# Splitting a resident-table lookup into an early and a late part in a recommendation tower

### What is the reference?

```python
e = jnp.stack([tbl_0[ids[:, 0]], ..., tbl_25[ids[:, 25]]], axis=1)
combined = jnp.concatenate((dense[:, None, :], e), axis=1)           # 512 x 27 x 128
interactions = jnp.einsum('bfd,bgd->bfg', combined, combined)
iu, ju = jnp.triu_indices(27, k=1)
z = jnp.concatenate((dense, interactions[:, iu, ju]), axis=1)
h = jnp.concatenate([z, dense], axis=1)                              # 512 x 607
h = jnp.maximum(h @ W_top1 + b_top1, 0.0)                            # 512
h = jnp.maximum(h @ W_top2 + b_top2, 0.0)                            # 256
y = h @ W_top3
```

### What was edited?

Only the first six resident tables are looked up ahead of tile 0, for all 512 samples. The other four are gathered for tile 0 (20 gathers in place of 16) and looked up for the other three tiles (384 samples) behind the layers of tile 0; VectorE makes the first three of their 18 masks, and splits the first pair, ahead of tile 0's products. The last pair's rows are packed for tile 1 straight from PSUM. The ids of the resident tables come as 16-bit integers in two loads and are compared with a column of row numbers, where they were 32-bit, loaded in five and converted by ScalarE to offset 16-bit floats that were compared with a constant. The early tables are loaded a pair at a time, and the weights (padded, 3,584 columns) in one load. For tiles 2 and 3 the packing of the known rows moves behind the copies of the transposed pairs.

```diff
-RESIDENT = 10
+EARLY, LATE = 6, 4
+RESIDENT = EARLY + LATE
...
+GROUPS = [[(f, 4, 1 + RESIDENT + f) for f in (0, 4, 8, 12)] + [(GATHERED, LATE, 1 + EARLY)]] + [
+    [(f, n, 1 + RESIDENT + f) for f, n in ((0, 4), (4, 4), (8, 4), (12, 3), (15, 1))]] * (TILES - 1)
+NG = 5
 T_BANKS = 3
+COLUMNS = [sum(n for _, n, _ in groups) for groups in GROUPS]
...
...
 RAW_PAIRS = 3
...
+EARLY_GROUPS = {0: [0], 1: [1, 2], 2: [3, 4]}
+MASKS_AHEAD = 3
 WARM_UP = 9
...
-        look_bank = [half_bank[0], half_bank[1], bank[0], bank[1]]
-        NL = len(look_bank)
+        look_banks = [half_bank, l1_bank, half_bank, half_bank, l1_bank]
...
+        def samples(b):
+            return slice(0 if b < EARLY_PAIRS else P, BATCH)
+        def looked(r):
+            n = BATCH - samples(r // 2).start
+            return look_banks[r // 2][r % 2][:, 0:n]
+        def made(step, b):
+            return mask[:, step % MASKS, :, samples(b)]
...
+        def pack_looked(r):
+            return (slots(1 + r, 1), looked(r)[:, 0:P].rearrange("d (f q j) -> d q j f", f=1, q=QUADS))
+        def keep_looked(r):
+            return known[:, 1 + r, samples(r // 2)], looked(r)
...
         def _(sp):
...
+            sp.dma_start(ids_h[:, 0:2, :], first_ids.partition_broadcast(P)).then_inc(s_first_ids, 16)
+            for b in range(EARLY_PAIRS):
+                n = 2 * n_rows[2 * b] * D
+                sp.dma_start(table[:, b, 0:n], early[b]).then_inc(s_table[b], 16)
+                if b == 0:
+                    sp.dma_start(ids_h[:, 2:, :], other_ids.partition_broadcast(P)).then_inc(s_other_ids, 16)
+            sp.dma_start(known[:, 0, :], dense_t).then_inc(s_dense, 16)
+            sp.dma_start(w_sb[:], weights).then_inc(s_w, 16)
+            for r in range(EARLY, RESIDENT):
+                sp.wait_ge(s_low, 2 * (r // 2 - RAW_PAIRS) + 2)
+                sp.dma_start(raw(r), late[r - EARLY].rearrange("(p k) d -> p (k d)", p=P)
+                             ).then_inc(s_table[r // 2], 16)
...
+                if t == 0:
+                    pe.wait_ge(s_known, EARLY)
+                else:
+                    pe.wait_ge(s_known_dve, t)
...
-                else:
-                    pe.wait_ge(s_known, RESIDENT)
...
+                if t == 1:
+                    pe.wait_ge(s_keep_act, 1)
+                    pe.wait_ge(s_keep_dve, 1)
...
                 mm.then_inc(s_l3, 1)
                 if not last:
                     turn(t + 1, 4)
+                    if t == 0:
+                        for b in range(EARLY_PAIRS, len(PAIRS)):
+                            look_up(b)
                     ready(t + 1)
             pe.wait_ge(s_ident, 1)
             keep_busy(WARM_UP)
-            for b in range(len(PAIRS)):
+            for b in range(EARLY_PAIRS):
+                if b == 2:
+                    pe.wait_ge(s_known, 2)
                 look_up(b)
                 for g in EARLY_GROUPS[b]:
                     turn(0, g)
...
+            def make_mask(b, k):
+                step = first_step[b] + k
+                if k == 0:
+                    dve.wait_ge(s_first_ids if b == 0 else s_other_ids, 16)
+                if step >= MASKS:
+                    dve.wait_ge(s_used, step - MASKS + 1)
+                row = row_id[n_rows[2 * b]] + k
+                nc.vector.tensor_scalar(made(step, b), ids_h[:, 2 * b:2 * b + 2, samples(b)],
+                                        col_sb[:, row:row + 1], None, ALU.is_equal).then_inc(s_mask, 1)
...
+            def lower_part(r):
+                b = r // 2
+                if b >= SPLIT_PAIRS:
+                    dve.wait_ge(s_used, first_step[b - SPLIT_PAIRS + 1])
+                dve.wait_ge(s_high, r + 1)
+                nc.vector.tensor_tensor(split(low, r), raw(r), split(high, r).bitcast(F32),
+                                        ALU.subtract).then_inc(s_low, 1)
...
-            for b, rs in enumerate(PAIRS):
-                if b >= SPLIT_PAIRS:
-                    dve.wait_ge(s_used, first_step[b - SPLIT_PAIRS + 1])
-                for k in range(n_rows[rs[0]]):
-                    step = first_step[b] + k
-                    if k == 0:
-                        dve.wait_ge(s_idh, b + 1)
-                    if step >= MASKS:
-                        dve.wait_ge(s_used, step - MASKS + 1)
-                    nc.vector.tensor_scalar(mask[:, step % MASKS], ids_h[:, b], float(k), None,
-                                            ALU.is_equal).then_inc(s_mask, 1)
+            for b in range(EARLY_PAIRS):
+                for k in range(n_rows[2 * b]):
+                    make_mask(b, k)
                     if k in (0, 1):
-                        r = rs[k]
-                        dve.wait_ge(s_high, r + 1)
-                        nc.vector.tensor_tensor(split(low, r), raw(r), split(high, r).bitcast(F32),
-                                                ALU.subtract).then_inc(s_low, 1)
-            dve.wait_ge(s_w1d, 16)
-            nc.vector.tensor_tensor(w1_sum[:], w1d_sb[:, 0, :], w1d_sb[:, 1, :], ALU.add).then_inc(s_w1sum, 1)
+                        lower_part(2 * b + k)
+            dve.wait_ge(s_w, 16)
+            nc.vector.tensor_tensor(w1_sum[:], w_sb[:, W1D:W1D + HID1], w_sb[:, W1D + HID1:W1D + 2 * HID1],
+                                    ALU.add).then_inc(s_w1sum, 1)
+            ahead = [(b, k) for b in range(EARLY_PAIRS, len(PAIRS)) for k in range(n_rows[2 * b])]
+            for b, k in ahead[:MASKS_AHEAD]:
+                make_mask(b, k)
+                if k in (0, 1):
+                    lower_part(2 * b + k)
...
                 if more:
-                    nc.vector.tensor_copy(*pack_known(t + 1, 0, KNOWN_ON_DVE)).then_inc(s_known_dve, 1)
                     pack_group(t + 1, 0)
                 dve.wait_ge(s_ptr, t * K_TILES + 3)
                 nc.vector.tensor_copy(pairs[0:K_PAIRS, 2, :], pt_bank[2][0:K_PAIRS, 0:P]).then_inc(s_pair_dve, 1)
+                if 1 <= t and more:
+                    nc.vector.tensor_copy(*pack_known(t + 1, 0, KNOWN_ON_DVE)).then_inc(s_known_dve, 1)
                 dve.wait_ge(s_l1, t * 2 + 2)
...
+                if t == 0:
+                    for b, k in ahead[MASKS_AHEAD:]:
+                        make_mask(b, k)
+                        if b > EARLY_PAIRS and k in (0, 1):
+                            lower_part(2 * b + k)
+                    dve.wait_ge(s_used, first_step[-1])
+                    nc.vector.tensor_copy(*pack_looked(RESIDENT - 2)).then_inc(s_known_dve, 1)
+                    nc.vector.tensor_copy(*keep_looked(RESIDENT - 2)).then_inc(s_keep_dve, 1)
...
         def _(act):
...
+            def upper_parts(b):
+                act.wait_ge(s_table[b], 16 if b < EARLY_PAIRS else 32)
                 if b >= SPLIT_PAIRS:
                     act.wait_ge(s_used, first_step[b - SPLIT_PAIRS + 1])
                 for r in PAIRS[b]:
-                    act.wait_ge(s_table[r], 16)
                     nc.scalar.copy(split(high, r), raw(r)).then_inc(s_high, 1)
...
-            for b in range(len(PAIRS)):
-                split_pair(b)
-                if b >= 1:
-                    keep(b - 1)
-                    for g in EARLY_GROUPS[b - 1]:
-                        pack_group(0, g)
+            upper_parts(0)
+            upper_parts(1)
+            keep(0)
+            upper_parts(2)
+            pack_group(0, 0)
+            keep(1)
+            pack_group(0, 1)
             act.wait_ge(s_dense, 16)
-            act.wait_ge(s_known, RESIDENT - 2)
-            nc.scalar.copy(*pack_known(0, 0, RESIDENT - 1)).then_inc(s_known_dve, 1)
-            keep(len(PAIRS) - 1)
-            act.wait_ge(s_known, RESIDENT)
-            nc.scalar.copy(*pack_known(0, RESIDENT - 1, 2)).then_inc(s_known_act, 1)
-            for g in EARLY_GROUPS[len(PAIRS) - 1]:
-                pack_group(0, g)
+            act.wait_ge(s_known, EARLY - 2)
+            nc.scalar.copy(*pack_known(0, 0, EARLY - 1))
+            upper_parts(3)
+            pack_group(0, 2)
+            keep(2)
+            act.wait_ge(s_known, EARLY)
+            nc.scalar.copy(*pack_known(0, EARLY - 1, 2)).then_inc(s_known_act, 1)
+            pack_group(0, 3)
+            pack_group(0, 4)
+            upper_parts(4)
...
-                if more:
-                    act.wait_ge(s_prod, t + 1)
-                    nc.scalar.copy(*pack_known(t + 1, KNOWN_ON_DVE, 1 + RESIDENT - KNOWN_ON_DVE)
-                                   ).then_inc(s_known_act, 1)
                 for k in (0, 1):
                     act.wait_ge(s_ptr, t * K_TILES + k + 1)
                     nc.scalar.copy(pairs[0:K_PAIRS, k, :], pt_bank[k][0:K_PAIRS, 0:P]
                                    ).then_inc(s_pair_act, 1)
                 if more:
                     pack_group(t + 1, 1)
+                if 1 <= t and more:
+                    nc.scalar.copy(*pack_known(t + 1, KNOWN_ON_DVE, 1 + RESIDENT - KNOWN_ON_DVE)
+                                   ).then_inc(s_known_act, 1)
...
```

(113 more changed lines are left out.)

72 lines of the change are left out of this document (21 added, 51 removed).

### What does the profiler show before the change?

One profiled execution on the slowest core, in us unless ns is written; L12 is line 12 of the kernel. 1 busy time (PEld: TensorE's weight loads), 2 busy tenths in 40 slices (PEclk: granted clock), 3 DMA queues, 4 the chain that ended last, 5 costly groups with the idle time before them and its releaser, 6 DMA issues.

```text
span 122.2 us, 3397 instructions
## 1 busy us (share of the span) xinstructions
PE 95.9 (78%) x1504; PEld 83.2 (68%) x1504; DVE 58.7 (48%) x98; ACT 45.2 (37%) x75; POOL 68.3 (56%) x70
## 2 busy tenths in 40 slices
PE   5802999999999999974499960596993869857993
PEld 5702778888888888853498930585982869657991
DVE  0019989989899999500064420018051361404111
ACT  4055720953918839023027230007521092301221
POOL 2877888888888888778787787878730000000000
PEclk9999999999999999999558997559999999985999
DMA  2999999999972212112121121212110000000000
GB/s 73 180 379 389 391 387 319 248 348 389 398 292 63 56 35 60 47 43 68 44 70 51 43 64 48 68 44 56 51 43 0 0 0 0 0 0 0 0 0 1
DMA packets 5816, 14.52 MB, mean 119 GB/s; under 512 B 1615, under 2 KB 2127, under 8 KB 5807
## 3 DMA queue, kind: packets, MB, share of 16 engines
q1 hardware_dynamic: 3614, 10.19, 24.9%
q0 software_dynamic: 2048, 4.20, 12.4%
q10 hardware_dynamic: 144, 0.01, 0.1%
HBM read 14.39 MB, written 0.00 MB: 118 GB/s over the span
## 4 chain that ended last, share of the span: by engine, by line
PE 53%; issue 18%; DVE 13%; DMA 7%; ACT 6%; SPq 1%; DVEq 0%
PE prod L251 14%; PE bank L271 10%; PE bank L251 8%; PE prod L285 8%; DMA table<-in_tbl 7%; PE prod L348 6%; DVE mask L395 5%; ACT xT L491 4%; PE bank L265 4%; DVE inter_s L412 3%; DVE low L400 2%; PE bank L356 2%; DVE xT L381 1%; PE bank L278 1%; ACT high L460 1%
## 5 line engine op out<-in xcount | busy, mean ns | idle before, releaser
L229 POOL DMA_INDIRECT emb<-in_tbl,ids_sb x64 | 67.6, 1056 | 20.6 <-issue 18.9
L395 DVE TENSOR_SCALAR mask<-ids_h 128x1024 fp32r<-128x1024 f16 x42 | 28.6, 732 | 9.1 <-ACT ids_h L454 7.7
L251 PE MATMUL prod<-mask,high 128*128 128x512 f32 x52 | 22.2, 427 | 5.7 <-ACT high L460 5.7
L285 PE MATMUL prod<-xT 128*27 128x27 f32 x1024 | 13.5, 213 | 13.2 <-issue 10.9
L285 PEld LDWEIGHTS prod<-xT 128*27 128x27 f32 x1024 | 12.4, 125 | 14.8 <-issue 14.3
L251 PE MATMUL prod<-mask,low 128*128 128x512 f32 x52 | 21.7, 418 | 0.0
L412 DVE STREAM_TRANSPOSE inter_s<-prod 128x288 f32<-128x288 f32 (+1 forms) x8 | 4.6, 612 | 29.8 <-PE prod L285 18.1
L251 PEld LDWEIGHTS prod<-mask,high 128*128 128x128 f32 x52 | 10.7, 206 | 8.3 <-issue 6.0
L271 PE MATMUL bank<-pairs,w1p_sb 117*128 117x128 f32 x96 | 11.6, 277 | 2.6 <-ACT pairs L495 2.6
L488 ACT COPY pairs_s<-inter_s 128x117 f32<-128x117 f32 x8 | 2.4, 296 | 29.9 <-DVE inter_s L412 27.3
L271 PEld LDWEIGHTS bank<-pairs,w1p_sb 117*128 117x128 f32 x96 | 11.0, 192 | 3.1 <-issue 3.1
(11 more groups left out here) (39 smaller groups left out, 88.9 us busy)
## 6 DMA issues: line engine op xcount, KB each, us to landing
table<-in_tbl SPq DMA_DIRECT2D x8, 512.0 KB, 10.3
ids_i<-in_resident_ids SPq DMA_DIRECT2D x5, 512.0 KB, 9.4
table<-in_tbl SPq DMA_DIRECT2D x2, 640.0 KB, 12.0
emb<-in_tbl,ids_sb POOLq DMA_INDIRECT x64, 3.2
w1p_sb<-in_w_pairs SPq DMA_DIRECT2D x1, 702.0 KB
w1d_sb<-in_w_dense SPq DMA_DIRECT2D x1, 512.0 KB, 12.6
w_sb<-in_w SPq DMA_DIRECT2D x1, 512.0 KB, 16.6
known<-in_dense_t SPq DMA_DIRECT2D x1, 256.0 KB, 10.7
```

The costliest lines, as they stand in the source:

```text
L229: nc.gpsimd.indirect_dma_start(out=emb[:, t % EMB_TILES, f, :], out_offset=None, in_=gathered[f], in_offset=bass.IndirectOffsetOnAxis(ap=i ...
L251: mm = nc.tensor.matmul(look_bank[r % NL][:, :], split(part, r)[:, k * D:(k + 1) * D], mask[:, step % MASKS, r % 2, :], start=(k == 0 and ...
L285: mm = nc.tensor.matmul(prod[SLOT_PITCH * q:SLOT_PITCH * q + SLOTS, i, 0:SLOTS], x, x, start=True, stop=True)
L395: nc.vector.tensor_scalar(mask[:, step % MASKS], ids_h[:, b], float(k), None, ALU.is_equal).then_inc(s_mask, 1)
```

### How fast was the old version?

| | |
|---|---|
| time, median of 3 (range) | 122.29 us (122.04 to 123.1) |
| the profiled execution: time, span | 124.04 us, 122.2 us |
| mean granted TensorE clock in it | 0.93 of full |
| busy: TensorE, its weight loads | 95.9 us (78%), 83.2 us (68%) |
| busy: VectorE, ScalarE, GpSimd | 58.7, 45.2, 68.3 us |
| chain that ended last: TensorE, VectorE, ScalarE, DMA, issue | 53%, 13%, 6%, 7%, 18% |
| DMA | 14.52 MB, mean 119 GB/s |

### Faster or slower?

The edit saved 2.7% of the run time.

| | before | after |
|---|---|---|
| time, median of 10 (range) | 122.76 us (122.04 to 123.81) | 119.43 us (119.15 to 120.58) |
| ratio, 95% interval | | 0.9727 (0.9682 to 0.9773) |
| profiled execution: time, span | 124.04, 122.2 us | 119.74, 117.9 us |

The change gained 3.3 us where 9.3 were forecast. The profiled execution of before lies 1.3 us above its median, that after 0.3 us, so the traces differ by 4.3 us where the medians differ by 3.3.

A forecast was written before the change was run, and what follows sets the result against it. TensorE was taken to bound the lookups, with VectorE close beside it. Tile 1's start 6.6 us earlier and 2.6 us from packing in tiles 1 and 2 made 9.2 us saved, for a forecast of 113.0 us, 108.5 to 118.0.

The forecast's parts named there:

- the packing of the known rows: Ahead of the pair copies: moved under layer 1, it saves 1.3 us each in tiles 1 and 2.
- the split lookup makes tile 1 start 6.6 us earlier: Lookups around tile 0: 18 of 42 steps go behind its layers, so tile 1 starts near 66 us instead of 72.6.
- The sum itself: Start of tile 1: savings of about 4 and 1.5 us, costs of about 1 us, given as 6.6 us.
- the date of 38 us for tile 0: End of the early lookup: tile 0 should start near 38 us, where it started at 56.6 before.
- Start 1.5 us earlier: First lookup step: comes 1.5 us earlier, with 256 KB of ids instead of 512 KB and no conversion on ScalarE.
- Late lookup 12.3 us, VectorE under it with about 11: Lookup behind tile 0: 18 steps of 384 columns take TensorE 12.3 us (was 16.4), while VectorE needs about 11 us.
- One microsecond for transposes and packing: End of the lookup: four more transposes and a longer packing cost about 1 us.
- other tiles may fall: TensorE's clock in the products, left open: tiles other than tile 1 may get a lower clock; no size given.
- The rival that masks at half pace make the time 125 us: VectorE in both lookups: 16-bit masks take about 1.2 us each, time about 125 us; slower had chance 0.04.
- The hope that dense lookups shorten tile 1's products: TensorE's clock: dense lookups right ahead of tile 1 may shorten its 9.5 us of products; no size given.
- GpSimd's 68 gathers: GpSimd's queue: gathers issued about every 1.3 us end near 90 us, ahead of tile 3's need.
- tile 0's layers done near 53 us: Behind tile 0's products: its layers are through near 53 us, after a start near 38 us.

### Why was the prediction wrong: right direction, three times too large?

**The main cause of the gain.** The kernel became 3.3 us faster (122.76 to 119.43, ratio 0.9727) because the packing of the known rows, 1.66 us on ScalarE ahead of the copies of the transposed pairs, left the path between one tile's products and the next. The kernel before with only that packing moved (and VectorE's share of it, 0.7 us) took 119.24 us, ratio 0.9733 (0.9649 to 0.9816): the whole gain, to within about a microsecond. The changed kernel with the packing put back for two of the three tiles took 121.55 us. In the trace the layers of tiles 0 to 2 fell from 10.4 us each to 8.9, 9.1 and 9.4; not by the full 1.66, since TensorE's own layer 1 and transposes are then the next limit. The prediction counted 3.1 us for this (0.5 in tile 0 and 1.3 in each of two); measured were 1.5, 1.3 and 1.0. That step held. That tile 0 gave 1.5 is partly luck of the trace: its layers ran at a full clock there, and took 9.6 to 10.3 us in five other traces of kernels with this packing order, where the granted clock was 0.83 to 0.92.

**The step that failed: the split lookup makes tile 1 start 6.6 us earlier.** It said that 18 lookup steps with 384 columns behind tile 0 save 4.1 us, that the start is 1.5 us earlier, that transposes and a longer packing cost 1 us, and that tile 1 starts at 66 us in place of 72.6. Tile 1 started at 70.6, and 1.5 of those 2.0 us are the packing that left tile 0's layers. With the packing moved and no split the time was the same as with both (119.24 and 119.43 us): the split, forecast at about 6 us, is worth nothing that these runs can tell from zero, with about a microsecond to either side. Term by term:

- *The sum itself.* Its stated terms, 4.1 + 1.5 - 1, and 0.5 for tile 0's packing, make 5.1 us. The other 1.5 of the 6.6 stand in no term: the 6.6 is a new date held against an old one. The new dates were built on lookups at 7.3 us a pair, read in a stretch from 30 us on; the old ones hold a first pair that took 10.15 us, since TensorE starts at half pace, 0.43 us a matmul against 0.23, after it stood idle from 5.7 to 11.5 us. Both kernels pay for that slow start, so it should have dropped out of the difference. That it accounts for just these 1.5 us is a reading and not shown, as the prediction does not say how the date of 38 us for tile 0 was made (it was 42.15).
- *Start 1.5 us earlier.* It was 0.2 us later, and between 10.7 and 11.7 us in five traces with the merged load, against 11.4 and 11.5 in two with the old one. The ids did arrive sooner, but both tables of the pair now land together, so both upper parts are made in a row and the lower ones behind them, with a gap of 0.5 us on TensorE that the kernel before did not have.
- *The first pair of tables.* It took 11.3 us in place of 10.15. Half a microsecond of that is the gap just named; the rest is when the full pace came, which moved between 14.5 and 18.7 us from trace to trace and is no cost of the change.
- *Late lookup 12.3 us, VectorE under it with about 11.* 13.7 us. TensorE's sum was right. VectorE was busy for 11.85 us, and the order of its work was left out: the two lower parts of the last pair, 1.4 us each, come close together, and only three masks were ready, which leaves TensorE idle for 1.25 us. With six masks made ahead, the kernel took 118.0 us, ratio 0.9598. With all 512 columns looked up behind tile 0 it took 121.79 us, so that the columns left out save 2.4 us and not 4.1.
- *One microsecond for transposes and packing.* The hand-over grew from 2.3 us to 3.2 us, and there are two of them, the second of 0.45.

In the two traces, of the 4.1 us go 1.4 (a late lookup of 13.7 us), 1.15 (the first pair), 0.9 and 0.45 (hand-overs) and 0.2 (the start): nothing is left, where the lookups and the start together are 0.3 us shorter. The slow start differs by chance between them, so by itself the split may be worth about a microsecond at tile 1, which started at 70.6 and 69.3 us in two traces with the split and at 70.85 in the one with the packing moved and no split. The clock takes that back: tile 2's products took 5.3 to 5.6 us in all six traces with the split and 3.9 and 4.1 us in the two without. The prediction had left this open ("other tiles may fall") and put it at nothing. Why the lowered clock falls on tile 2 with the split was not tried.

**What else held or fell.** The rival that masks at half pace make the time 125 us did not come: a mask of 1,024 elements took 759 ns, 732 before. The Trainium skill, in "VectorE: DVE Perf Modes", section "What auto-detection actually checks", gives the two-port mode to an operation with a single source where source and destination are in SBUF and their outermost sizes are even or equal, with 16-bit types on all sides asked for by the other modes alone; by that rule 16-bit integers in should not matter, and the trace agrees but for 4%. The hope that dense lookups shorten tile 1's products fell: 9.2 us at a granted clock of 0.65, before 9.5 at 0.64. GpSimd's 68 gathers were checked for tile 3 alone, where they were in time; tile 1's were close. Issued every 1.25 us, the last of them landed at 54.5 us in the trace with the packing put back, and TensorE waited 0.3 us for it. The prediction had tile 0's layers done near 53 us, before these rows can be there, so even with everything else right tile 1 would have started about a microsecond later than at 66 us (an estimate from this landing time). One step was also careless: the dates were read in a profiled execution of 124.04 us, 1.75 us longer than the median of 122.29 that the sum was subtracted from.

### What carries over to other kernels?

Splitting a stage that keeps one engine full moves its work; it gains only the work that is really left out, and here the cut cost a second hand-over (0.45 us) and a gap while the feeding engine caught up (1.25 us), so count those before the dates of what follows. Then ask of every other engine whether it is ready at the new dates: here the gathers for tile 1 had no slack left. A short copy that stands between one product and the next transposes, on an otherwise idle engine, is worth its place in the queue: three such moves gave the 3.3 us, where moving 14 us of lookups gave nothing that could be measured. When a new schedule is priced, take differences between like stretches, and not new dates from a steady pace against old dates that hold a slow start.

### What did the runs show of the hardware?

TensorE's slow start can be bought off, and the time hardly moved. Busy until 11.0 us, it ran the first pair at 0.228 us a matmul from the first on, where it needed 0.427 after 6 us of idleness (until 18.7 us in the changed kernel). That is the step between 1.2 and 2.4 GHz; the Trainium skill, "TensorE: Matmul & The Clock Gate", section "Wait — 56ns, not 53.3ns?", states 426.7 ns for a 512-column matmul at the lower level, with which the trace agrees, and 215.7 at the higher, where this trace has 228. Yet the time fell by only 0.3 us, not told from zero.

When the full pace comes differs from one trace to the next, and so do the clock and the length of tile 0's layers, by up to 1.4 us in kernels that have the same work there:

| kernel | full pace from, us | first pair, us | layers of tile 0, us | granted clock in them |
|---|---|---|---|---|
| before | 17.1 | 10.15 | 10.4 (packing on the path) | 0.87 |
| before, packing moved | 15.0 | 9.15 | 9.7 | 0.92 |
| changed | 18.7 | 11.3 | 8.9 | 1.00 |
| changed, packing put back | 16.3 | 10.1 | 9.4 (0.3 of it a wait for a gather) | 1.00 |
| changed, six masks ahead | 18.1 | 11.5 | 9.6 | 0.90 |
| changed, all 512 columns | 15.2 | 9.7 | 9.8 | 0.84 |
| changed, first pair in two loads | 14.5 | 9.4 | 10.1 | 0.84 |
| changed, kept busy until 11.0 us | from the first | 8.8 | 10.3 | 0.83 |

In the seven traces without the packing on the path an early full pace goes with long layers, so that part of what one stretch gains the other loses; that the one brings the other was not tried. It does mean that a difference of a microsecond between two single traces says little, and that a change of that size has to be read from the medians.

The granted clock in the records can be wrong. In the trace of before it is 1.00 from 11.48 to 16.74 us, with 13 matmuls in 5.26 us, and also 1.00 from 17.13 to 21.40, with 20 in 4.27:

```profile
11.48:16.74 5.26, 5.26 (x13) 3.99 (x13) 5.14 (x8) 3.24 (x3) 4.04 (x5) 1.00 1.03 389
17.13:21.40 4.27, 4.27 (x20) 3.52 (x19) 4.27 (x6) 0.00 (x0) 3.36 (x4) 1.00 1.06 338
```

In the changed kernel's trace the same half pace stands with a record of 0.50. The distance between like matmuls tells the clock, where the record in the trace of before hides it.
